# Expert weights loaded one transfer per step, in a loop of SyncE, instead of eight in each of the first four steps

### Which function is being tuned?

```
mod = (silu(c) @ wmod)                       # per batch: sa, ca, ga, sb, cb, gb
ga, gb = sign(ga|gb) * max(|ga|gb|, 0.25)
h = layernorm(x) * (1 + ca) + sa
x = x + ga * attention(h)
h = layernorm(x) * (1 + cb) + sb
x = x + gb * experts(h)

attention: q, k, v of 16 heads of 8 channels
    q', k' = relu(q @ proj[h]), relu(k @ proj[h])        # 64 features a head
    out[l] = sum_{s<=l} (q'[l].k'[s]) v[s] / (sum_{s<=l} q'[l].k'[s] + 1e-6)
    return out @ out_w + out_b

experts: e = argmax(h @ gate_w.T + gate_b + expert_bias)  # one of 8 per token
    return relu(h @ w1[e] + b1[e]) @ w2[e] + b2[e]        # 128 -> 512 -> 128
```

### What was edited?

The loads leave steps 0 to 3. SyncE's steps are no longer written by `steps` but spelled out: steps -3 to 3 unrolled, a loop for i = 1 to 8 (steps 4 to 35), a second loop for i = 9 to 14 (steps 36 to 59), and the rest. At the end of each step of the first loop there is one load: expert i - 1, its part u (0: w1, 1: w2, 2: b2, 3: b1), u being the step's place in the pass. The expert's number is now a register, so source and destination address are worked out at run time. The other engines' programs are unchanged.

```diff
-            def load_experts(es):
-                for e in es:
-                    load(w1_sb[:, e, 0:DFF], w1[e], "ffn_weights_in")
-                    load(w2_sb[:, e, :].rearrange("p (c d) -> p c d", c=CHUNKS),
-                         w2[e, :, :].rearrange("(c p) d -> p c d", p=P), "ffn_weights_in")
-                    load(w1_sb[:, e, COL_B2:WW], b2[e][None, :].to_broadcast([P, E]), "ffn_weights_in")
+            w1_rows = w1.rearrange("e p f -> (e p) f")
+            w2_rows = w2.rearrange("e (c p) d -> p e c d", p=P)
+            b1_cols = b1.rearrange("e (c p) -> p e c", p=P)
+            def load_expert_part(e, part):
+                if part == 0:
+                    load(w1_sb[:, bass.ds(e, 1), 0:DFF].rearrange("p o f -> p (o f)"), w1_rows[bass.ds(e * P, P), :], "ffn_weights_in")
+                elif part == 1:
+                    load(w2_sb[:, bass.ds(e, 1), :].rearrange("p o (c d) -> p o c d", c=CHUNKS), w2_rows[:, bass.ds(e, 1), :, :], "ffn_weights_in")
+                elif part == 2:
+                    load(w1_sb[:, bass.ds(e, 1), COL_B2:WW].rearrange("p o d -> p (o d)"), b2[bass.ds(e, 1), :].to_broadcast([P, E]),
+                         "ffn_weights_in")
+                else:
                     with nc.allow_non_contiguous_dma(reason="bias columns"):
-                        load(w1_sb[:, e, COL_B1:COL_B2], b1[e].rearrange("(c p) -> p c", p=P), "ffn_weights_in")
+                        load(w1_sb[:, bass.ds(e, 1), COL_B1:COL_B2], b1_cols[:, bass.ds(e, 1), :], "ffn_weights_in")
...
-                if isinstance(n, int) and 0 <= n < UNROLL:
-                    load_experts(range(n * EXPERTS // UNROLL, (n + 1) * EXPERTS // UNROLL))
-            steps(sp, step, FIRST, LAST)
+            def one(n):
+                step(n, n // UNROLL, n % UNROLL, lambda k: 0 <= n + k < TILES)
+            for n in range(FIRST, UNROLL):
+                one(n)
+            with sp.Fori(1, 1 + EXPERTS) as i:
+                for u in range(UNROLL):
+                    step(i * UNROLL + u, i, u, lambda k: True)
+                    settled(sp)
+                    load_expert_part(i - 1, u)
+            with sp.Fori(1 + EXPERTS, GROUPS - 1) as i:
+                for u in range(UNROLL):
+                    step(i * UNROLL + u, i, u, lambda k: True)
+            for n in range((GROUPS - 1) * UNROLL, LAST + 1):
+                one(n)
```

### Where does the old version spend its time?

The page is one execution under the profiler, slowest core; times in us unless marked ns, Lnnn a source line. Parts: engine busy times, 40 slices in busy tenths (PEclk is TensorE's granted clock), DMA queues, the critical chain, the costliest instruction groups (busy, mean ns, idle before and its releaser), DMA issues.

```text
span 743.5 us, 34059 instructions
## 1 busy us (share of the span) xinstructions
PE 681.5 (92%) x10144; PEld 595.4 (80%) x10144; DVE 601.3 (81%) x2346; ACT 508.2 (68%) x1380; POOL 403.4 (54%) x745
## 2 busy tenths in 40 slices
PE   3997989999999999999999999999996299999992
PEld 1376878888888888888888888888885199999992
DVE  7755668888988888888988888898886578888882
ACT  1274667877877787787777778777763177777771
POOL 2223445555546555555555555565553257777795
PEclk9998899999999999999999999999998599999996
DMA  2245643443444344344344334433430645555440
GB/s 75 67 105 159 175 105 99 111 115 97 108 112 102 100 115 109 97 110 117 96 109 115 97 102 118 103 100 109 112 98 25 193 118 146 136 139 140 133 130 14
DMA packets 118838, 81.99 MB, mean 110 GB/s; under 512 B 15887, under 2 KB 113441, under 8 KB 118800
## 3 DMA queue, kind: packets, MB, share of 16 engines
q1 hardware_dynamic: 111840, 63.20, 34.4%
q0 software_dynamic: 6528, 17.72, 6.5%
q10 hardware_dynamic: 432, 0.61, 0.3%
HBM read 49.87 MB, written 32.15 MB: 110 GB/s over the span
## 4 chain that ended last, share of the span: by engine, by line
PE 73%; DVE 9%; issue 7%; DMA 4%; SPq 3%; ACT 1%; POOL 1%; DVEq 0%; POOLq 0%; ACTq 0%
PE ring L1143 9%; PE ring L992 8%; PE ring L984 8%; PE o_ps L1009 7%; PE f_ps L949 5%; PE f_ps L1109 4%; PE o_ps L1153 4%; PE f_ps L1153 4%; PE ring L1081 4%; PE o_ps L1002 3%; DVE scoresT L648 3%; PE m_ps L949 3%; PE m_ps L1016 2%; PE m_ps L1091 2%; PE m_ps L1018 2%
## 5 line engine op out<-in xcount | busy, mean ns | idle before, releaser
L648 DVE TENSOR_TENSOR scoresT<-ring,causal 128x512 f32<-128x512 f32 x256 | 158.3, 680 | 1.9 <-PE ring L984 1.9
L984 PE MATMUL ring<-qfT,kfT 64*128 64x128 f32 x2048 | 132.4, 279 | 0.0
L984 PEld LDWEIGHTS ring<-qfT,kfT 64*128 64x128 f32 x2048 | 120.1, 189 | 10.7 <-issue 10.7
L455 POOL TENSOR_TENSOR h_tmp<-xn,mod_bc 128x128 f32<-128x128 f32 x64 | 28.8, 450 | 170.0 <-DVE xn L773 128.1
L992 PE MATMUL ring<-stack,proj_st 96*128 96x128 bf16 x1024 | 97.3, 224 | 12.0 <-DMA stack<-parts_dram 7.6
L992 PEld LDWEIGHTS ring<-stack,proj_st 96*128 96x128 bf16 x1024 | 67.6, 100 | 32.0 <-DVE scoresT L648 18.0
L515 ACT ACTIVATE qfT<-ring 128x512 f32<-128x512 f32 x128 | 75.9, 594 | 20.7 <-PE ring L992 20.6
L478 POOL DMA_INDIRECT out_x<-spare,res_i x72 | 72.1, 1002 | 22.6 <-issue 19.5
L1009 PE MATMUL o_ps<-scoresT,vaug 128*32 128x128 f32 x2048 | 81.0, 275 | 0.0
L412 POOL DMA_INDIRECT dispatch<-stage,slot_i x64 | 65.7, 1027 | 24.5 <-issue 20.0
L522 ACT ACTIVATE kfT<-ring 128x512 f32<-128x512 f32 x128 | 70.0, 609 | 1.8 <-PE ring L992 1.4
(11 more groups left out here) (200 smaller groups left out, 1826.9 us busy)
## 6 DMA issues: line engine op xcount, KB each, us to landing
parts_dram<-parts SPq DMA_DIRECT2D x192, 64.0 KB
stack<-parts_dram SPq DMA_DIRECT2D x64, 192.0 KB, 3.0
stack<-parts_dram SPq DMA_DIRECT2D x64, 128.0 KB, 3.1
xt<-dispatch SPq DMA_DIRECT2D x36, 200.0 KB, 2.4
qfT<-dispatch SPq DMA_DIRECT2D x36, 200.0 KB, 2.5
x_in<-in_L_attn_x SPq DMA_DIRECT2D x64, 64.0 KB, 2.4
stack<-parts_dram SPq DMA_DIRECT2D x64, 64.0 KB, 3.2
w_sb<-in_L_ffn_w SPq DMA_DIRECT2D x16, 256.0 KB
```

What stands on the lines that cost most here:

```text
L648: v.tensor_tensor(scoresT[:, 4 * k:4 * k + 4, :], ring[:, (base + k) % 4, :].rearrange("p (j t) -> p j t", j=4), causal[:, None, :].to_bro ...
L984: last = mm(ring[:, (base + 2 * G + h) % 4, P * (j % 4):P * (j % 4) + P], kfT[rows, j, :], qfT[u % 2][rows, j, :], start=True, stop=True, ...
```

### What were the times without the change?

| | |
|---|---|
| median of 3 runs | 745.84 us (742.25 to 747.66) |
| profiled execution | 745.27 us, of which the span of its instructions is 743.5 |
| busy: TensorE, VectorE, ScalarE, GpSimd | 681.5, 601.3, 508.2, 403.4 us |
| mean granted TensorE clock | 0.967 of full |
| moved by DMA | 81.99 MB, 110 GB/s on average |

### What did the forecast say?

TensorE bounds nearly all of the 64 steps, but waits for SyncE in early ones. Profiled 745.27 minus 12.9 gives 732.4, from the median 732.9; added loads cost 0. Forecast 732.6 us, own range 729.5 to 735.5, wider range to 738.5.

### What happened to the run time?

Run time went down by 1.6%.

The changed kernel takes 734.17 us (median of 4 runs, 731.71 to 735.11) against 746.02 beside it (4 runs): ratio 0.984, 95% interval 0.981 to 0.987, so 11.9 us less, where 732.6 and 13 us less were forecast. Its profiled execution took 734.24 us with a span of 732.4.

A forecast was written before the change was run, and what follows sets the result against it.

The forecast's parts named there:

- SyncE is the late one in steps 0 to 3, by its issue time: Steps 0 to 3: with eight weight loads each, SyncE's rounds take 11.2 us against TensorE's 8.07, so `stack` comes late.
- Three long steps become ordinary, 12.9 us: Steps 2, 3 and 5: without the weight issues, 37.14 us become three steps of 8.07, gaining 12.9 us.
- the 7.9 to 8.5 us named as a sign: TensorE's score matmuls, once a step: their starts should lie 7.9 to 8.5 us apart from step 0 on.
- Step 1's part at 50.3, step 6 at 89 to 90: Step 1's part goes out at 50.3 instead of 53.63; step 6 starts at 89 to 90 instead of 102.38.
- A load costs SyncE 0.9 us: Steps 4 to 35: one issue plus address arithmetic per added load, 0.4 to 0.9 us, top end 2.2; 0.9 taken.
- The cover is 1.25 us of idle SyncE and 0.9 of landing slack in every step: Steps 4 to 35: TensorE loses nothing until a load costs SyncE about 2.15 us; cost taken 0, bounds 0 and 3 us.
- theory P: Loop steps with added small loads: 2.15 us of cover every step, so 734 us with two, 747 to 766 with four.
- A load's bytes delay nothing: SyncE's queue in steps 4 to 35: transfers ahead of the next x_in and parts stay within the 0.9 us cover; nothing added.
- the 0.35 us from the earlier trace rows: Parts issued behind the first eight loads landed 2.45 us after their last issue began, against 2.10 in a quiet step.
- An unchanged expert stage: Expert stage after the 64 steps: named as a sign, it should stay as it was in the profile after.

The follow-up runs named there:

- the run with 60 fillers: Changed kernel plus 60 semaphore increments nobody waits for, on SyncE between its steps' end and its wait for the tables: 732.63 us, ratio 0.984.
- the second profile of the changed kernel: The changed kernel itself, unaltered, run and profiled again beside the kernels with added loads: 732.73 us, ratio 0.985 against the kernel before.
- the load and two small ones: Changed kernel with two added 1 KB loads a step in steps 4 to 35, into an unread scratch tile: 738.75 us, ratio 0.992 against the kernel before.
- the four extra issues: Changed kernel with four added 1 KB loads a step in steps 4 to 35, into an unread scratch tile: 766.45 us, ratio 1.032 against the kernel before.

### Why the prediction came out, step by step

- *SyncE is the late one in steps 0 to 3, by its issue time.* Held: the same eight loads elsewhere cost the same (746.48), and eight issues of 1 KB cost 9 to 11 of the 12 us.
- *Three long steps become ordinary, 12.9 us.* Held in the profile: 12.91 by step 7. The sum came out by parts that balance: the three steps fell to 7.88 or 7.89, not 8.07 (0.6 more), and step 0 took 9.28 instead of 8.52 (0.8 less). So the closeness of 12.91 to 12.9 is partly luck, and step 0 lies outside the 7.9 to 8.5 us named as a sign. Its 32 scores took 3.79 us instead of 2.92. The clock row reads 1.00 for both, but the run with 60 fillers has the same 3.79 with 0.50 in that row, so the lower level is the likely reason. Step 0 varies from 8.4 to 9.3 over eleven profiles and took 8.41 in the second profile of the changed kernel, so this is no effect of the change.
- *Step 1's part at 50.3, step 6 at 89 to 90.* The part went out at 51.07, step 0 being later; step 6 started at 89.47.
- *A load costs SyncE 0.9 us.* Mis-sized, 0.69: the issue 0.37 to 0.42, and about 0.3 of gap.
- *The cover is 1.25 us of idle SyncE and 0.9 of landing slack in every step.* This step failed as put. The landing slack serves once: the load and two small ones cost about 1.7 us, less than 2.15, and TensorE still lost 2.5 us in each of two steps. What serves in every step beside the wait for ScalarE is the wait for GpSimd's parts, 0.77, in the middle of the issues, which I counted into the round (in its 2.6 us of parts) and not as cover. The two sums (2.15 and 2.05) are close by accident, and the four extra issues came out near theory P because of that. The change itself didn't test this step: its 0.69 us fit into the wait for ScalarE alone.
- *A load's bytes delay nothing.* Held for the change: x_in lands after 2.3 us in the loop with the loads and 2.4 in the kernel before, `stack` after 3.0 to 3.2 in both. But the 0.35 us from the earlier trace rows undersold the queue. There, the eight loads took 5.24 us to issue, and at the 227 GB/s of the earlier trace rows an estimate of their drain is 5.1 us, so they can have drained while they were issued. In three large loads the same bytes made two long steps where three small loads made none. So some 2 to 3 us that I put down to issue time are the bytes'.
- *An unchanged expert stage.* 1.3 us longer in the profile after, with the second tile 0.87 later; in the second profile, with the same late tile, 0.1 longer. So most of the 1.3 is spread between executions. It is part of why that profile gained 11.1 and not 12.9 us; the medians fell by 11.9, and by 12.4 in the second run.

### What carries over to other kernels?

Where an engine both feeds a pipeline and fetches for later, price the fetches by its issue time first: eight issues of half a microsecond on a round of 6.5 made it the bound for as long as they lasted, and a wait of TensorE cost about as much again in clock. Spread them so that each round stays under the period, and count as cover what the engine waits for in every round, in the middle of its issues too; slack of latency behind it was spent once only here. Merging loads saves issue time, but puts more bytes at once ahead of the urgent transfers on the same queue: merged in place they gave 738, spread one a step 733 to 734.

### What did the runs show that I had not expected?

- Four row loads of the expert stage took 1.93 us to issue in nine programs and 2.30 to 2.31 in both profiles of the changed kernel; 60 idle instructions ahead of them brought back the 1.93.
- Eight loads of 1 KB took SyncE 4.98 us to issue in step 0 where eight of 1.16 MB took 5.24: the price of an issue hangs little on its size.
- A landing of `stack` took 4.4 us instead of 3.2 in step 2 of two programs, the one with two extra issues and the one with 60 fillers, without a weight load ahead of it, and made step 3 there 0.9 us longer. Why isn't shown.
